# A transformer layer on one core: the last step gets a form of its own, and the last row's feed-forward tiles begin inside it

### What is the reference?

```python
x = x + attn(layernorm(x), W_in, b_in, W_out, b_out)      # 8 rows x 1024 tokens x 256, 16 heads of 64, rotary, causal
x = x + ffn(layernorm(x), w_gate, w_up, w_down)           # 256 -> 704 -> 256
# fp4_linear(x, w): both operands quantised to FP4 in blocks of 16 along the inner axis, then multiplied
# h = silu(fp4_linear(x, w_gate)) * fp4_linear(x, w_up);  out = fp4_linear(h, w_down)
```

### What does the change do?

The loop over rows ends at row 6. Row 7 has its own inner loop for g = 0 to 2, and then a step with `final=True`, which no step follows. In it the next row's layer norm, the first-pair (p = 0) queries and keys, the next step's head and all loads for a next row are left out, and its slots run on to 59. Eight tile streams, one for each tile of row 7, start at slots 28, 29, 31, 35, 36, 38, 40 and 42 (`TAIL_AT`); `TAIL_LEAD` moves a tile's layer norm and input quantisation one slot earlier (1) or later (-1) against the rest of it. They read `resid` in place and add into it; `mid` is not read for row 7, and each tile is stored straight from `resid`. Each has working buffers of its own: the rotary buffer's two halves, the sine and cosine tables, arena, the values buffer, and as transposed operands parts of `qs`, `kh`, `kl` and `xT`. Tile 4 takes the buffers of the two ordinary streams. What a tile must wait for so that its buffers are dead stands in `tail_begin`.

```diff
-FFN0_TAIL = (0, 1, 2, 3)
-TAIL_SLOTS = DN_SLOT + 4
+TAIL_AT = (28, 29, 31, 35, 36, 38, 40, 42)
+TAIL_LEAD = (1, 1, 0, -1, -1, -1, -1, -1)
+TAIL_SLOTS = TAIL_AT[-1] + DN_SLOT + 1
...
-            with eng.Fori(1, B) as b:
+            with eng.Fori(1, B - 1) as b:
                 with eng.Fori(0, G - 1) as g:
                     one(Step(b, g, True, False), Step(b, g + 1, True, False))
                 one(Step(b, G - 1, True, True), Step(b + 1, 0, True, False))
+            with eng.Fori(0, G - 1) as g:
+                one(Step(B - 1, g, True, False), Step(B - 1, g + 1, True, False))
+            one(Step(B - 1, G - 1, True, True, final=True), None)
...
-                for slot in range(HEAD, SLOTS + 1):
+                for slot in range(HEAD, TAIL_SLOTS if step.final else SLOTS + 1):
                     for part in parts:
                         part(step, slot)
-                        if slot >= UNITS:
+                        if slot >= UNITS and not step.final:
                             part(following, slot - UNITS)
...
+        def ffn_tiles(s, slot):
+
+            if s.ffn:
+                for m in range(2):
+                    yield streams[m], s.nf, slot - FFN0[m]
+            if s.final:
+                for t in range(NT):
+                    yield tail[t], t // 3, slot - TAIL_AT[t]
...
+            def final_step(s):
+                for half in range(2):
+                    place(s.qkv(1), 1, half)
+                for m in range(2):
+                    ffn_store(s.b - 1, 2 * s.g + m, m, s.nf)
+                for t in range(NT):
+                    sp.wait_ge(tail[t].sig.fin, t // 3 + 1)
+                    settle(sp)
+                    sp.dma_start(out[s.b, t * P:(t + 1) * P, :], resid[:, t, :]).then_inc(t_out, 16)
...
+            def tail_begin(st):
+
+                if st.tile < 2:
+                    dve.wait_ge(placed[1][st.tile], PLACED * B * G)
+                elif st.tile == 3:
+                    dve.wait_ge(t_mm, NGRP * TAIL_N + GROUP0[UNITS - 1])
+                elif st.tile in (5, 6, 7):
+                    dve.wait_ge(t_mm, NGRP * (TAIL_N + 1))
+                    dve.wait_ge(pv_mm, NBLOCK * (TAIL_N + 1))
+                dve.wait_ge(proj_add, 4 * (TAIL_N + 1) + st.tile // 2 + 1)
+                settle(dve)
+                if st.tile != 4:
+                    dve.memset(st.h[:, FF:FFP], 0.0)
```

More of the change, by code:

```diff
@@ L281, in seq_program, with __init__ @@
         mid_out = [sem(f"mid_out{c}") for c in range(4)]
-        f_in = [sem(f"f_in{k}") for k in range(4)]
-        f_out = [sem(f"f_out{k}") for k in range(4)]
+        f_in = [sem(f"f_in{k}") for k in range(2)]
+        f_out = [sem(f"f_out{k}") for k in range(2)]
         PLACED = 16 * 2 * 12
         class Step:
-            def __init__(self, b, g, ffn, last, first=False):
-                self.b, self.g, self.ffn, self.last, self.first = b, g, ffn, last, first
+            def __init__(self, b, g, ffn, last, first=False, final=False):
+                self.b, self.g, self.ffn, self.last, self.first, self.final = b, g, ffn, last, first, final
+                self.turn = last and not final
                 self.n = b * G + g
@@ L393, in fw_load, with before_f, linked, chain_of @@
+        def before_f(st, f):
+            return TAIL_N - G if st.tile is not None else f
+        def linked(st, f, k):
+            return (LINKS * f if st.tile is None else 0) + k
+        def chain_of(st, slot):
+            return [e for e in CHAIN.get(slot + st.lead, ()) if e[0] != "qh"] + [e for e in CHAIN.get(slot, ()) if e[0] == "qh"]
         def fw_load(u):
@@ L706, in fill @@
             def fill(s, slot):
-                for p in range(2):
+                for p in ((1,) if s.final else (0, 1)):
                     if slot - QKV0[p] in QK_AT:
@@ L711, in fill @@
                     v_piece(s, V_SLOT.index(slot))
-                if s.last and slot in LN_SLOT:
+                if s.turn and slot in LN_SLOT:
                     k = LN_SLOT.index(slot)
@@ L742, in scores @@
                     pe.wait_ge(rope_mul, 4 * s.qkv(1) + u - 5)
-                if u in (24, 25):
+                if u in (24, 25) and not s.final:
                     pe.wait_ge(rope_mul, 4 * s.qkv(0) + u - 21)
@@ L1226, in ffn_chains @@
                     fw_chain(s, slot)
[L1227 to L1229 removed]
+                for st, f, at in ffn_tiles(s, slot):
+                    ffn_chain(st, f, at)
             def ln(s, slot):
[L1232 removed]
+                if s.turn:
                     if slot in LN_NORM:
@@ L1314, in ffn @@
             def ffn(s, slot):
-                if s.ffn:
-                    for m in range(2):
-                        ffn_piece(streams[m], s.nf, slot - FFN0[m])
+                for st, f, at in ffn_tiles(s, slot):
+                    ffn_piece(st, f, at)
             def ln(s, slot):
-                if s.last and slot in LN_STAT:
+                if s.turn and slot in LN_STAT:
                     ln_power(s.b + 1, LN_STAT.index(slot))
             def rope(s, slot):
-                for p in range(2):
+                for p in ((1,) if s.final else (0, 1)):
                     for half in range(2):
```

175 lines of the change are left out of this document (75 added, 100 removed).

### Where does the old version spend its time?

One profiled execution on the slowest core, in us unless ns is written; L12 is line 12 of the kernel. 1 busy time (PEld: TensorE's weight loads), 2 busy tenths in 40 slices (PEclk: granted clock), 3 DMA queues, 4 the chain that ended last, 5 costly groups with the idle time before them and its releaser, 6 DMA issues.

```text
span 3436.0 us, 75890 instructions
## 1 busy us (share of the span) xinstructions
PE 3048.5 (89%) x21871; PEld 2501.4 (73%) x21871; DVE 2533.7 (74%) x5144; ACT 1936.0 (56%) x4756; POOL 1748.9 (51%) x1951
## 2 busy tenths in 40 slices
PE   4999799998999999998999989999899989999855
PEld 3777577877777777777777777777777767777744
DVE  4666667787777867777777876778677786777766
ACT  2666565655665555565566556656556656555511
POOL 4555454564555555455455545555545554554521
PEclk7999899999999999999999999999999999999977
DMA  7333343433333343333443334333433334333310
GB/s 254 101 104 108 104 108 93 104 92 106 105 94 87 103 112 97 94 95 100 114 105 87 97 97 112 90 92 105 112 98 94 93 97 119 97 83 100 100 52 19
DMA packets 226648, 345.69 MB, mean 101 GB/s; under 512 B 56720, under 2 KB 101776, under 8 KB 226320
## 3 DMA queue, kind: packets, MB, share of 16 engines
q1 hardware_dynamic: 226320, 342.07, 36.8%
HBM read 112.21 MB, written 25.17 MB: 40 GB/s over the span
## 4 chain that ended last, share of the span: by engine, by line
PE 39%; DVE 28%; SPq 14%; issue 10%; DMA 5%; ACT 2%; DVEq 1%; POOL 1%; ACTq 0%; POOLq 0%
PE ps L659 7%; PE ps L784 6%; PE ps L767 6%; PE ps L661 6%; PE ps L660 6%; DVE rot L1063 5%; DVE nmax L1097 5%; SPq L519 4%; SPq L518 4%; SPq L517 4%; PE ps L751 3%; PE ps L752 3%; DVE qtmp L1022 2%; DVE h L1026 2%; DMA mid<-resid 1%
## 5 line engine op out<-in xcount | busy, mean ns | idle before, releaser
L1281 POOL TENSOR_SCALAR arena<-arena,rinv 128x128 f32<-128x128 f32 (+7 forms) x1029 | 800.3, 778 | 1483.3 <-DVE rinv L1105 1482.6
L915 ACT ACTIVATE arena<-ps,nmax 128x128 f32<-128x128 f32 (+7 forms) x1029 | 769.9, 748 | 707.1 <-DVE nmax L1097 676.3
L1097 DVE TENSOR_REDUCE nmax<-ps 128x1 f32<-128x128 f32 (+7 forms) x1029 | 765.7, 745 | 407.0 <-PE ps L754 387.9
L938 ACT COPY arena<-ps 128x512 f32<-128x512 f32 (+3 forms) x1538 | 695.4, 485 | 449.7 <-PE ps L767 310.2
L767 PE MATMUL ps<-identf,arena 128*128 128x128 f32 x4610 | 687.2, 276 | 5.0 <-ACT arena L938 3.6
L751 PE MATMUL ps<-kh,qs 128*128 128x384 f32 (+5 forms) x1541 | 565.5, 368 | 107.1 <-ACT arena L915 66.5
L784 PE MATMUL ps<-arena,v 128*64 128x256 f32 (+1 forms) x5120 | 555.2, 363 | 12.3 <-ACT arena L938 12.3
L752 PE MATMUL ps<-kl,qs 128*128 128x384 f32 (+5 forms) x1541 | 533.1, 347 | 0.0
L767 PEld LDWEIGHTS ps<-identf,arena 128*128 128x128 f32 x4610 | 500.8, 143 | 7.1 <-ACT arena L938 4.4
L784 PEld LDWEIGHTS ps<-arena,v 128*64 128x64 f32 x5120 | 345.6, 137 | 199.8 <-issue 31.9
L751 PEld LDWEIGHTS ps<-kh,qs 128*128 128x128 f32 x1541 | 299.7, 194 | 156.7 <-issue 116.3
(11 more groups left out here) (222 smaller groups left out, 5951.6 us busy)
## 6 DMA issues: line engine op xcount, KB each, us to landing
qs<-rot SPq DMA_DIRECT2D x1040, 64.0 KB, 2.0
kh<-rot SPq DMA_DIRECT2D x1040, 64.0 KB, 2.0
kl<-rot SPq DMA_DIRECT2D x1040, 64.0 KB, 2.0
w_in<-win_split SPq DMA_DIRECT2D x65, 512.0 KB, 3.8
w_v<-wv_split SPq DMA_DIRECT2D x33, 512.0 KB, 3.4
w_out<-wout_split SPq DMA_DIRECT2D x33, 512.0 KB, 4.0
resid<-in_x SPq DMA_DIRECT2D x9, 1024.0 KB, 5.9
mid<-resid SPq DMA_DIRECT2D x32, 256.0 KB, 3.4
```

The source lines that it names most:

```text
L915: act.activation(prob(u, 0, w).rearrange("p (c k) -> p c k", k=chunk), src, ACT.Exp, bias=nmax[:, u % STATS:u % STATS + 1], scale=1.0, acc ...
L938: act.copy(pt_dst(u, j0, nj), ps[:, 4 + tg % 2, 0:nj * P].rearrange("p (j q) -> p j q", q=P)).then_inc(pt_ok, 1)
L1097: dve.tensor_reduce(nmax[:, u % STATS:u % STATS + 1], ps[:, b0:b0 + w // chunk, 0:chunk], axis=AX.XY, op=ALU.max, negate=True).then_inc(ma ...
L1281: pool.tensor_scalar(pr, pr, rinv[:, u % STATS:u % STATS + 1], 1.0, ALU.mult, ALU.mult).then_inc(prob_ok, 1)
```

### How fast was the old version?

| | us |
|---|---|
| median of 3 runs (lowest, highest) | 3442.53 (3437.18, 3443.06) |
| the profiled execution, its time | 3437.81 |
| its span | 3436.0 |
| TensorE busy in the span | 3048.5 (89%) |
| VectorE busy | 2533.7 (74%) |
| ScalarE, GpSimd busy | 1936.0 (56%), 1748.9 (51%) |

### Faster or slower?

The edit saved 1.5% of the run time.

The median fell from 3442.80 us (3437.18 to 3443.07, 4 runs) to 3389.47 us (3384.19 to 3396.37, 4 runs): a ratio of 0.985, 95% interval 0.9825 to 0.9875, 53.3 us less. In a second comparison on another chip it was 3398.91 against 3445.34, 0.9858 (0.9837 to 0.988), 46.4 less. The forecast was 3390 with a range of 3370 to 3418, so the number holds; several of the terms it was made of do not, and they cancelled.

What follows compares the result with a forecast made beforehand. It took TensorE to bound the steps and four tiles wanting the same engine to slow the rounds. Slot 36's end at 3268.3 plus 119.6 gave span 3387.9; with 1.8 around it 3389.7, named 3390, range 3370 to 3418.

Steps and rivals of the forecast that it cites:

- the last stretch: From slot 36's projection add in the step before the final one to the span's end; forecast 217.0 us.
- To slot 25: Final step's start to slot 25's projection add: removed queries and keys save 5.5 us, giving 54.5 (bounds 51 and 60).
- the model: The step before the last (3074.5 to 3170.9), without next-row layer norm or loads; 60.0 us to slot 25, then 18.8 and 17.5.
- Slots 26 to 31: Final step: 10.1 us of added tile work makes VectorE the bound; 24.2 us, 5.4 over the step before.
- Slots 32 to 36: Final step: TensorE work removed and added nets half a microsecond more; 18.0 us, slot 36 ending at 3268.3.
- After slot 36: Remaining tiles: 85 us VectorE work, 15 waits, 5 slowing beside GpSimd, 14.6 ending; 119.6 us in all.
- The ending: Last wide quantisation to span's end, tiles 6 and 7, TensorE perhaps at half clock; 14.6 us (bounds 12 and 18).
- Fetch at a boundary: Added loop entry and exit only trade one boundary for another; 0 us (bounds -3 and +3).
- Half clock: Rival: behind slot 36 TensorE stays at 1.2 GHz, matching VectorE's load, and waits double to 30; 3408 us, chance 0.22.
- Slower by stalls in rows 1 to 6: Rival: the re-placed loop body stalls 2.94 us at all 24 step boundaries, adding 70 us; 3460, chance 0.03.

Runs made afterwards that it cites:

- the peeled kernel: The kernel before with its outer loop ended at row 6 and row 7 behind it as its own inner loop and last step; 3433.49 us, ratio 0.9983.

### Why was the prediction right or wrong, step by step?

The sum for the last stretch was 217.0 us (3387.9 - 3170.9); it measured 222.1 and 223.4.

- **To slot 25: wrong in size.** 54.5 forecast, 57.4 and 59.1 measured. I took all of the removed matmuls' 5.5 us off because TensorE was 93% busy; 0.9 to 2.6 came off. TensorE is now 51.60 busy of 57.4: 4.2 us less work than in the model, and 1.6 more idle. That the maxima, exponentials and normalisations set the pace once TensorE is relieved is my reading of it, not tested. The other value, 59.1, may be the 1.5 us of the branches back once more; without loops it was 57.4, but so it was in four profiles with both of them. Within my bounds of 51 and 60.
- **Slots 26 to 31: wrong, and beyond the bound.** 24.2 forecast, 27.9 measured, 9.1 over the model where I allowed 9. The step that failed is the idle time I left VectorE: 1.1 us forecast, 3.7 measured (24.17 busy of 27.9, against 23.1 forecast). 3.1 of it lies in slots 26 to 29, and the longest piece is a wait that my sum did not have, tile 0's own chain waiting for GpSimd while the next maximum stands behind it in the queue:

```profile
3235.25 0.41 DVE L1180 TENSOR_SCALAR rot<-resid,rot 128x256 f32<-128x256 f32 x1 [1.63 <-POOL rot L1316]
```

  In slots 30 to 33 VectorE sets the pace, as forecast, and work put there lengthens the step by its own length (7.5 us of work, 7.7 longer). TensorE's clock fell to 0.90 in these slots (0.74 in slots 30 to 33), which I had not counted at all; what that cost is not isolated, VectorE being busy 18.54 of the 19.33 us there.
- **Slots 32 to 36: mis-sized.** 18.0 forecast, 20.1 measured, at a clock of 0.88 (1.00 from slot 33's add on, where TensorE had no idle time). Slot 36 ended 105.4 us into the step instead of 97.4, at 3277.1. The prediction had named 3276 as the point that refutes its model of the step; by it, that model is refuted.
- **After slot 36: right in mechanism and close in size.** VectorE 91.03 us busy against 92 forecast (85, 2 and 5); length 116.7 against 119.6. Waits for TensorE did gather where they were expected: VectorE is busy only 14.62 of 20 us in 3320 to 3340, where TensorE is at 18.09, and 5.77 of the last 18.8. The larger part is in the last 18.8, where its waits for TensorE alone are 10.4. No load is waited for.
- **The ending:** 14.6 forecast; from the last wide quantisation to the end it was 14.4 (3379.4 to 3393.8).
- **Fetch at a boundary: wrong.** I put it at 0 with bounds of 3 on either side. It was a gain of 5.6 us, shown with the peeled kernel; falling forward is no exchange of one boundary for another. The stall at each new boundary that would have given 3391 to 3393 did not come either: the stalls stand at branches back, and the change took one away.
- **Half clock:** the mean was 0.73 and 0.75, above the 0.7 I had named, and VectorE's idle time was 25, under 30, so the rival did not take over. But its mechanism was at work: with unread matmuls and a clock of 0.86 or 0.94, 4 to 6 us went away behind slot 36.
- **Slower by stalls in rows 1 to 6:** did not happen; yet rows 0 to 6 differ by up to 11 us from one profile to another, from stalls of the kind that rival was made of. The one profile of the kernel before has the shortest of them; the ratios of the medians fit the last stretch and row 7 without any such loss.

Summed up: the step cost 8.0 more than forecast, the end 2.9 less, row 7's start gave 5.6 that were not in the sum. There is luck in the total besides. The sum takes 48.1 us (12.6 and 35.5) off one execution, 3437.81, which lies 4.7 under the median of its kernel; taken off the median it gives 3394.4, and the other 4 us of "52 less" have no cause in the forecast. The loss of 5.1 in the stretch and the gain of 5.6 at row 7's start cancelled, and the first comparison gave 53.3 us less than before, where the second gave 46.4 less and 3398.91. The mechanism holds in outline; that the median came within 1 us of 3390 is luck.

### What carries over to other kernels?

Work put through an in-order queue into a stage that is bound already is hidden only where nothing waits behind it. Between two maxima 7.5 us of it stretched the step by 7.7, or 5.9 by 3.7; in slots 34 to 36, where no maximum follows, 4.6 us cost 0.4. Price each such place by itself from the rows of the stage. The larger gain was plain omission: a last iteration that prepares a next one which does not come cost 18.8 us in the step, and the way through memory and the lockstep another 16 (12.6, where the old form had waited 7.7 for loads, and 3.6). And look at the lengths of equal loop iterations before tuning inside them: here they came in steps of 1.5 us, and taking away the branch was worth more than the whole change.

### What did the runs show of the hardware?

- The same step of about 96 us took 96.4, 97.9 or 99.3 us while it stood in a loop, in no order that I could see, and 95.7 in 19 of the 21 first to third steps of rows 1 to 7 when written out (97.5 and 97.2 in the other two); a row's first step behind the outer branch back took 99.5 to 105.5, with 2 and 4 instruction packets in the 15 us around its start, in both kernels counted. Written out, the whole program had a median 57.8 us below that with the loops, both with eight unread matmuls (3391.28 - 3333.48, on two chips; 59.1 between the profiled spans).
- TensorE's granted clock was 0.73 in a stretch where it was busy 72 of 116 us, 0.86 with four and 0.94 with eight unread matmuls a slot; tile 6's down projection then had its matmuls 0.12 us apart instead of 0.21.
- Matmuls of which nobody reads the result shortened a stretch in which TensorE idled 44 us, by 3.9 us with four a slot and by 5.6 with eight; twice as many gave 111.1 us for 111.4, and made the last wait longer by 0.6.
